# Second half of a head's solve, its output and its output norm moved into the levels of the following step

**Profile.** The page is one execution under the profiler, slowest core; times in us unless marked ns, Lnnn a source line. Parts: engine busy times, 40 slices in busy tenths (PEclk is TensorE's granted clock), DMA queues, the critical chain, the costliest instruction groups (busy, mean ns, idle before and its releaser), DMA issues. The chain is left out here.

```text
span 578.9 us, 25808 instructions; the slowest of 8 cores (562.8 to 578.9 us)
## 1 busy us (share of the span) xinstructions
PE 486.1 (84%) x10834; PEld 365.1 (63%) x10834; DVE 399.8 (69%) x966; ACT 340.3 (59%) x765; POOL 306.8 (53%) x422
## 2 busy tenths in 40 slices
PE   2866778799989896989798888798898979899996
PEld 1456666566756674757575656576676747677774
DVE  4997677766697768676777678667677686955122
ACT  3456555675677565666677567566576656742410
POOL 2057575556665565555567375655566655564101
PEclk9978789796999699877999799859697998999999
DMA  8810010101010101001010101010101000000001
GB/s 236 270 38 2 1 33 4 38 4 38 3 41 4 38 3 40 3 8 35 3 40 8 34 5 39 3 38 3 40 3 39 4 7 4 8 4 7 2 2 37
DMA packets 6450, 16.96 MB, mean 29 GB/s; under 512 B 960, under 2 KB 3264, under 8 KB 5824
## 3 DMA queue, kind: packets, MB, share of 16 engines
q1 hardware_dynamic: 6336, 15.32, 8.7%
HBM read 14.79 MB, written 0.52 MB: 26 GB/s over the span
## 5 line engine op out<-in xcount | busy, mean ns | idle before, releaser
L1133 DVE SCALAR_TENSOR_TENSOR acc<-bank,sm,acc 128x510 f32<-128x510 f32 x144 | 106.7, 741 | 29.0 <-ACT acc L812 27.8
L1496 POOL TENSOR_TENSOR G<-G 128x256 f32<-128x256 f32 (+2 forms) x96 | 60.0, 625 | 115.5 <-PE bank L434 51.5
L1169 DVE TENSOR_TENSOR KQ<-KQ,G 128x512 f32<-128x512 f32 (+1 forms) x112 | 87.1, 778 | 36.2 <-PE bank L451 17.8
L1504 POOL TENSOR_TENSOR KL<-KL,G 128x256 f32<-128x256 f32 x96 | 65.2, 679 | 22.3 <-PE bank L451 22.3
L878 ACT ACTIVATE M<-bank 128x128 f32<-128x128 f32 x80 | 22.0, 275 | 76.1 <-PE bank L468 57.3
L368 PE MATMUL bank<-xh,whi 128*128 128x512 f32 x96 | 49.9, 520 | 4.9 <-DVE acc L1133 4.3
L1514 POOL TENSOR_TENSOR osq<-osq,qsq 128x512 f32<-128x512 f32 x16 | 20.5, 1284 | 62.9 <-ACT osq L955 62.9
L468 PEld LDWEIGHTS bank<-Tm,L 32*32 32x32 f32 x2048 | 23.4, 108 | 33.1 <-issue 31.5
L942 ACT ACTIVATE U<-bank,b 128x128 f32<-128x128 f32 x64 | 20.0, 364 | 35.0 <-PE bank L540 18.5
L468 PE MATMUL bank<-Tm,L 32*32 32x32 f32 x2048 | 30.5, 195 | 11.2 <-DVE Tm L1224 7.0
L369 PE MATMUL bank<-xl,whi 128*128 128x512 f32 x96 | 39.8, 415 | 0.0
(11 more groups left out here) (165 smaller groups left out, 1290.9 us busy)
## 6 DMA issues: line engine op xcount, KB each, us to landing
wraw<-wh_dram SPq DMA_DIRECT2D x16, 448.0 KB, 3.3
wo<-wo_dram SPq DMA_DIRECT2D x1, 2048.0 KB, 21.0
slots<-wup_dram SPq DMA_DIRECT2D x1, 1024.0 KB, 10.6
slots<-wgt_dram SPq DMA_DIRECT2D x1, 1024.0 KB, 12.7
slots<-wdn_dram SPq DMA_DIRECT2D x1, 1024.0 KB, 15.4
wgb<-wgb_dram SPq DMA_DIRECT2D x16, 64.0 KB, 1.9
xt<-x_dram SPq DMA_DIRECT2D x1, 512.0 KB, 4.1
out_dram<-xt SPq DMA_DIRECT2D x2, 256.0 KB, 2.0
```

Of the source, the lines that this page charges most:

```text
L1133: STT(a, s, sm[:, c0 + 3 - j:c0 + 4 - j], a, ALU.mult, ALU.add).then_inc(S[f"cv{j}_{n}"], 1)
L1169: TT2(o, o, g, ALU.mult).then_inc(S[f"kq{2 * h}"], 1)
L1496: GT(G[2 * h][:, :].unsqueeze(2), g2[:, :, 0, :], g2[:, :, 1, :], ALU.mult)
L1504: GT(o, s, g, ALU.mult).then_inc(S[f"kl{2 * h}"], 1)
```

**Timings so far.**

| | before |
|---|---|
| time, median of 2 runs | 577.82 us (576.19 to 579.45) |
| profiled execution: time; span of the slowest core | 580.7 us; 578.9 us |
| spans of the 8 cores | 562.8 to 578.9 us |
| TensorE matmul busy | 486.1 us, 84% |
| VectorE busy | 399.8 us, 69% |
| ScalarE busy | 340.3 us, 59% |
| GpSimd busy | 306.8 us, 53% |

**Task.**

```python
def step(S, inp):
    qt, kt, vt, gt, bt = inp
    S = S * gt[..., None]
    pred = jnp.einsum('bhk,bhkv->bhv', kt, S)
    delta = (vt - pred) * bt[..., None]
    S = S + kt[..., None] * delta[:, :, None, :]
    o = jnp.einsum('bhk,bhkv->bhv', qt, S)
    return (S, o)
...
normed = o * jax.lax.rsqrt(jnp.mean(o * o, -1, keepdims=True) + EPS) * norm_w
o = normed * jax.nn.sigmoid(g2)
o = o.reshape(Bn, Tn, H * DV).astype(hidden_states.dtype)
return o @ Wo
```

**Change tried.** In the tail of a step, `solve_x`, `solve_1` and `output` of head b, with ScalarE's second solve copy and square, VectorE's `cross` and `gate_out`, and GpSimd's `out_squares`, are taken out. They run one step later, for the same head (now d), at levels 2, 4, 8 and 16. The norm (`out_norms`, `scales`) moves from level 2 to behind level 32 and 64, and `spread` and `scale_out` to the end of the step. `solve_x` and `solve_1` write to `bS` and not `bM`; the joined corner of the inverse goes to `bT`. A third buffer holds the squares of the queries. The drain is reordered likewise.

```diff
--- before.py
+++ after.py
@@ -168,7 +168,7 @@
         nh = sb("nh", [P, NC])
         mb = sb("mb", [P, NLEV, NC, BHALF])
-        qsq = [sb(f"qsq{p}", [P, TOK]) for p in range(2)]
+        qsq = [sb(f"qsq{i}", [P, TOK]) for i in range(3)]
         b2 = sb("b2", [P, HEADS, NC])
         L = [sb(f"L{p}", [P, NLEV, NC, SB]) for p in range(2)]
         LT32 = [sb(f"LT32_{p}", [P, NC, SB]) for p in range(2)]
@@ -277,6 +277,12 @@
                 if u.n > 1:
                     eng.wait_ge(S[n], value(n, u.n - 2))
+        def oldest(eng, u, *names):
+
+            for n in names:
+                if u.n > 2:
+                    eng.wait_ge(S[n], value(n, u.n - 3))
+
         def pipeline(step):
@@ -464,6 +470,8 @@
                 constant_wait(pe)
                 now(pe, u, f"ev{h}", f"t{h // 2}_ok")
+                if h == 2:
+                    before(pe, u, "u0_ok")
                 for c, _, rows in quarters():
                     last = mm(bM[rows, c * SB:(c + 1) * SB], L[p][rows, LEVELS.index(h), c, :], Tm[rows, c, :],
                               start=True, stop=True)
@@ -490,14 +498,11 @@
             def inv_t32(u):
                 now(pe, u, "m32_ok", "s16_ok")
-                if u.h == 0:
-                    pe.wait_ge(S["res_ok"], 2)
-                before(pe, u, "og_ok")
                 for c, _, first_rows, second_rows in joins():
                     whole = Tx[second_rows, c, second_rows]
                     if first_rows.start == 0:
                         mm(bT[second_rows, c * SB:(c + 1) * SB], whole, M[second_rows, c, :], start=True, stop=True)
-                    last = mm(bS[first_rows, c * SB:(c + 1) * SB], M[second_rows, c, :], whole, start=True, stop=True)
+                    last = mm(bT[first_rows, (NC + c) * SB:(NC + c + 1) * SB], M[second_rows, c, :], whole, start=True, stop=True)
                 last.then_inc(S["t32_mm"], 1)
             def inv_m64(u, p):
@@ -528,8 +533,11 @@
             def solve_x(u, p):
                 now(pe, u, "u0_ok", "ax_ok")
+                before(pe, u, "og_ok")
+                if u.h == 0:
+                    pe.wait_ge(S["res_ok"], 2)
                 for b in range(NB):
-                    last = mm(bM[:, (2 + b) * P:(3 + b) * P], AXc[p][:, b, 0:P], U[:, 2 * b, :],
+                    last = mm(bS[:, b * P:(b + 1) * P], AXc[p][:, b, 0:P], U[:, 2 * b, :],
                               start=True, stop=True)
                 last.then_inc(S["x_mm"], 1)
@@ -537,7 +545,7 @@
                 now(pe, u, "r_ok")
                 for b in range(NB):
-                    last = mm(bM[:, b * P:(b + 1) * P], Tx[:, 2 * b + 1, :], R[:, b, :], start=True, stop=True)
+                    last = mm(bS[:, (2 + b) * P:(3 + b) * P], Tx[:, 2 * b + 1, :], R[:, b, :], start=True, stop=True)
                 last.then_inc(S["u1_mm"], 1)
             def output(u, p):
@@ -594,18 +602,22 @@
                         dense(fill[h][0])
                         level_outputs(a.h, "before lv2")
                     level32(a) if h == 32 else level(a, h)
-                    if d and h == 2:
-                        out_norms(d)
                     if h > 2:
                         dense(fill[h][0])
+                    if d and h == 2:
+                        solve_x(d, p)
                     if d and h == 4:
-                        spread(d)
+                        solve_1(d)
+                    if d and h == 8:
+                        output(d, p)
                     spare(a.h, h)
                     level_outputs(a.h, f"m{h}")
                     if b:
                         inv_t32(b) if h == 32 else inv_t(b, h)
                     dense(fill[h][1])
                     level_outputs(a.h, f"t{h}")
+                if d:
+                    out_norms(d)
                 if b:
                     inv_m64(b, 1 - p)
                 if a:
@@ -621,19 +633,15 @@
                 if c:
                     key_norms(c)
                     diagonal(c)
-                if b:
-                    solve_x(b, 1 - p)
                 if c:
                     level(c, 1)
                 spare(a.h, 128)
                 level_outputs(a.h, "x")
-                if b:
-                    solve_1(b)
+                if d:
+                    spread(d)
                 level_outputs(a.h, "u1")
                 if e:
                     proj_g(e, p)
-                if b:
-                    output(b, 1 - p)
                 if a.h == HEADS - 2:
                     outputs({"o": EARLY_OUTPUTS}, "o")
@@ -768,18 +776,22 @@
             gate2(b, None)
             for h in INVERSE:
                 inv_m32(b, 1) if h == 32 else inv_m(b, 1, h)
+                outputs(INVERSE_OUTPUTS, f"m{h}")
                 if h == 2:
-                    out_norms(d)
+                    solve_x(d, 0)
                 if h == 4:
-                    spread(d)
-                outputs(INVERSE_OUTPUTS, f"m{h}")
+                    solve_1(d)
+                if h == 8:
+                    output(d, 0)
                 inv_t32(b) if h == 32 else inv_t(b, h)
                 outputs(INVERSE_OUTPUTS, f"t{h}")
+            out_norms(d)
             inv_m64(b, 1)
             outputs(INVERSE_OUTPUTS, "m64")
             inv_t64(b)
             solve_0(b, 1)
             outputs(INVERSE_OUTPUTS, "u0")
+            spread(d)
             solve_x(b, 1)
             outputs(INVERSE_OUTPUTS, "x")
             solve_1(b)
@@ -858,11 +870,11 @@
                 before(act, u, "ssk_mm")
                 A(ksq[:, :], kq[:, 0, :], ACT.Square).then_inc(S["ksq_ok"], 1)
-            def query_squares(u, p):
+            def query_squares(u):
                 now(act, u, "silu_q")
-                older(act, u, "st_mm")
-                A(qsq[p][:, :], kq[:, 1, :], ACT.Square, scale=Q_WEIGHT)
+                oldest(act, u, "st_mm")
+                A(qsq[u.h % 3][:, :], kq[:, 1, :], ACT.Square, scale=Q_WEIGHT)
             def v_norm(u, p):
@@ -939,7 +951,8 @@
                     before(act, u, "o_mm")
                 for b in range(NB):
                     c = 2 * b + part
-                    last = A(U[:, c, :], bM[:, b * P:(b + 1) * P], ACT.Copy, scale=b2[:, u.h, c:c + 1])
+                    src = bM[:, b * P:(b + 1) * P] if part == 0 else bS[:, (2 + b) * P:(3 + b) * P]
+                    last = A(U[:, c, :], src, ACT.Copy, scale=b2[:, u.h, c:c + 1])
                 last.then_inc(S[f"u{part}_ok"], 1)
             def gate2(u):
@@ -973,6 +986,8 @@
                     tap(c, "k")
                 if b:
                     inv_m(b, 4)
+                if d:
+                    solve(d, p, 1)
                 if c and a.h > 0:
                     gate_exp(c)
                     gate_ln(c)
@@ -983,7 +998,9 @@
                     tap(c, "q")
                 if b:
                     inv_m(b, 8)
-                query_squares(a, p)
+                query_squares(a)
+                if d:
+                    out_sq(d)
                 spare(a.h, 8)
                 if b:
                     inv_m(b, 16)
@@ -1023,13 +1040,9 @@
                     solve(b, 1 - p, 0)
                 level128(a, p)
                 v_norm(a, p)
-                if b:
-                    solve(b, 1 - p, 1)
                 queries(a, p)
                 if c:
                     odd_keys(c)
-                if b:
-                    out_sq(b)
             def spare(i, at):
@@ -1108,9 +1121,14 @@
             first_parts(gu)
             first_head(gu, first)
             b, d = pipeline(step)
-            gate2(b)
             for h in INVERSE:
                 inv_m(b, h)
+                if h == 4:
+                    solve(d, 0, 1)
+                if h == 8:
+                    out_sq(d)
+                if h == 16:
+                    gate2(b)
             half_chunks(b)
             inv_m64(b)
             inv_t64(b)
@@ -1239,7 +1257,7 @@
                 nc.vector.tensor_copy(Tm64[SB:H, :, 0:SB], bT[SB:H, 0:NC * SB].rearrange("p (c s) -> p c s", c=NC))\
                     .then_inc(S["t32_ok"], 1)
                 for _, _, r, t in joins()[0:2]:
-                    last = nc.vector.tensor_copy(Tx[r, :, t], bS[r, 0:NC * SB].rearrange("p (c s) -> p c s", c=NC))
+                    last = nc.vector.tensor_copy(Tx[r, :, t], bT[r, NC * SB:2 * NC * SB].rearrange("p (c s) -> p c s", c=NC))
                 last.then_inc(S["s32_ok"], 1)
             def cross(u, p):
@@ -1247,7 +1265,7 @@
                 now(ve, u, "x_mm")
                 before(ve, u, "u1_mm")
                 TT2(R[:, :, :], Vn[p][:, :, :].rearrange("p (b two) v -> p b two v", two=2)[:, :, 1, :],
-                    bM[:, 2 * P:4 * P].rearrange("p (b v) -> p b v", b=NB), ALU.subtract).then_inc(S["r_ok"], 1)
+                    bS[:, 0:2 * P].rearrange("p (b v) -> p b v", b=NB), ALU.subtract).then_inc(S["r_ok"], 1)
             def gate_out(u):
@@ -1279,37 +1297,37 @@
                 for h in INVERSE:
```

(41 more changed lines are left out.)

**Estimate beforehand.** TensorE's program order was taken to bound the steady steps. About 0.9 us gained (0.38 + 0.25 + 0.3) less some 0.4 us lost left 0.5 us a step, 7 us over 14 steps: 571 us, from 560 to 582.

**Effect.** Run time went down by 3.0%.

The changed kernel took 560.88 us (median of 11 runs, 558.41 to 565.07) against 580.06 us of the kernel before on the same chip (median of 10, 576.19 to 586.77). The ratio is 0.9698, with a 95% interval of 0.9659 to 0.9738: 3.0% faster, 17.5 us.

A forecast was written before the change was run, and what follows sets the result against it.

The forecast's parts named there:

- The wait for the sum of squares, 0.38 us a step, goes: TensorE's wait for GpSimd's sum of squares goes, the output being squared several levels ahead of its norm: 0.38 us a step gained.
- The key convolutions start about 1 us earlier: A shorter queue on VectorE, with two waits off TensorE gone, lets the key convolutions start about 1 us earlier.
- That takes half of TensorE's 0.6 us wait for the update of the inverse: Earlier key convolutions halve TensorE's 0.6 us a step wait for VectorE's update of the inverse: 0.3 us gained.
- It takes most of the 0.3 us wait for a convolution: Earlier key convolutions take most of TensorE's 0.3 us a step wait for a convolution: 0.25 us gained.
- The gate product on VectorE costs 0.4 us: The 0.69 us gate product, between levels 16 and 32 ahead of the joined-inverse copy, shows some 0.4 us a step.
- VectorE's 2.39 us multiplication of level 32: The 2.39 us multiplication beside the gate product, behind TensorE's 7.2 us of waiting for the joined inverse, should stay as frequent.
- The drain costs nothing: In the drain the moved products fill a queue that was full already, so 0 was put.
- The rival in which ScalarE's second copy of the solution: That copy delays the next inverse copy, the gate product the joined inverse: 0.8 us a step lost, 589 us; slower 0.10.

**Why the prediction was right in direction, and short by more than half.**

Forecast were 571 us, from 560 to 582, with 0.63 on a change within 2% and 0.27 on more; measured were 560.88 us, 3.0% faster. The direction held; the gain was 17.5 us and not 7. That the time lies just inside the range is partly luck: more was gained than the sum had, and more was lost, and the two worked against each other.

The main cause of the outcome is the order on GpSimd, not on TensorE. In the kernel before, GpSimd's copy of 16 small columns of per-head constants stood behind its 1.28 us sum of squares, which waited for ScalarE's square of the output. All of the next head's gate reads, taps and key convolutions hung on that copy, and through VectorE's queue so did TensorE's inverse at levels 8 and 16. With the copy put first in the kernel before, and nothing else changed, it took 565.8 us against 579.5 us (ratio 0.978, by its interval 7 to 18 us). With the copy held back in the changed kernel the whole gain went (576.1 us, ratio 0.999).

- **The wait for the sum of squares, 0.38 us a step, goes.** Right: 0.38 us before, none after.
- **The key convolutions start about 1 us earlier.** Right in mechanism, too small: VectorE's wait ahead of them went from 2.1 us to 0.4 us a step.
- **That takes half of TensorE's 0.6 us wait for the update of the inverse (VectorE's addition of a level's product).** Mis-sized: the wait went from 0.61 us to nothing.
- **It takes most of the 0.3 us wait for a convolution.** Failed: 0.25 us before, 0.29 us after. The wait for the value projection went, but the first key projection of the next step now comes early and waits for the last convolution (up to 0.7 us in the trace).
- **The gate product on VectorE costs 0.4 us, and VectorE's 2.39 us multiplication of level 32, behind which TensorE waits for the joined corner of the inverse, stays as frequent.** Failed. Over 88 steps of eight cores this multiplication ran beside GpSimd's split of the next weights in 51% of the steps before and in 86% after; beside it the changed kernel's takes 2.09 us on the mean, without it 0.69 us. TensorE's wait behind it grew from 0.96 to 1.71 us a step, about 10 us over 14 steps (an estimate). With the split moved ahead of the overlap, and the gate product left where the change put it, the wait was 0.48 us and the kernel took 548.2 us, so the gate product by itself was not the price. It is not the only thing that brings the overlap about either: with the columns put first in the kernel before, and no gate product moved, the wait was already 1.38 us and the share 72%. Where the multiplication started 0.2 to 0.5 us ahead of the split, in the kernel before, the split took 2.53 us and not its 2.08 us, and the multiplication 0.78 to 1.11 us. The 305 convolutions of the changed kernel that started well inside a GpSimd `tensor_tensor`, with one of their inputs in PSUM, took 0.74 us as they do alone. The Trainium skill, "SBUF — State Buffer", section "Who interferes with whom", says that a VectorE instruction with two inputs in SBUF contends with a GpSimd instruction that reads SBUF, and that the order of issue decides which one waits. The trace agrees in both points.
- **The drain costs nothing.** Slightly wrong: from the first solve product of head 14 to the end it takes 43.8 us against 42.6 us, on the mean of the eight cores.
- **Not in the sum: TensorE's stalls and its matmul time.** TensorE's waits that nothing in the profile releases fell by 0.50 us a step, and another 0.69 us a step of matmul time went, less than 0.2 us of it by a higher clock (an estimate: 0.37 us a step less of it ran at 1.2 GHz, where the gate's matmul takes 2.08 us against 1.13 us at 2.4 GHz). Moving the solve moves everything behind it in TensorE's stream. That such a move counts was shown in the kernel before: shifted by 40 small matmuls whose result is not used it took 569.0 us (ratio 0.986), shifted by 64 it took 582.4 us (1.006).

The sum was 0.5 us a step, and 1.42 us was measured. The step that failed was the size of what the earlier convolutions bring to TensorE, with the stalls and the matmul time missing beside it; the loss at the joined inverse, 0.75 us where 0.4 us was put, was larger too and had another cause. The rival in which ScalarE's second copy of the solution, waiting for its product, holds up the next inverse copy did not come: ScalarE waits 14.4 us in 11 times for that product from 180 to 480 us, but at level 8 TensorE's wait for ScalarE is not among the changed kernel's waits.

Two things stay open. How much of the 17.5 us is due to the stalls' new places in the changed kernel itself was not measured: no run put them back there, and there the savings and the overlap's loss work against each other (with the columns held back they cancel). And why the granted clock over the steps rises from 0.898 to 0.931 when the stream is shifted by 40 matmuls was not settled; with it the matmul time at 1.2 GHz falls from 5.84 to 3.81 us a step, and 0.73 us of the 1.08 us a step that this run gained are matmul time, only 0.35 us waits.

**What to carry to other kernels.**

Before a large move, follow the queue of the slackest engine: a copy of under 1 us behind a sum that waits for another engine held three engines up, and putting it first in the old kernel alone brought 12.5 us, where the whole change brought 17.5 us. When work is moved onto an engine, look what will then run beside its neighbour on GpSimd; the forecast of an overlap is a forecast of the order of two starts, here some 0.6 us apart. A change of TensorE's program of over 10,000 matmuls should be timed with a second, shifted copy before one or two per cent are credited to its order.

**What the runs showed of the hardware that was not expected.**

TensorE stalls at fixed places of its instruction stream, the same on all eight cores, mostly in the middle of a group of matmuls (88 of 104 stalls of over 0.3 us). Counted in its instructions (10,834 matmul passes, as many weight loads and 637 semaphore waits in the kernel before), the stalls of over 0.3 us inside the steps stand 256 instructions, or a multiple of it, apart, within two. In the kernel before all 104 of them leave a remainder of 187 to 189 when their place is divided by 256, and so do all 71 of the changed kernel, all 94 of the one shifted by 40 matmuls (160 instructions) and all 102 of the one shifted by 64 (256 instructions). With the columns held back in the changed kernel there are others besides. So the stalls keep to the stream's blocks of 256 and not to the work, and a shift moves other work onto these places: the run shifted by 256 instructions had its stalls and its time back, while that shifted by 160 gained 1.4%.

The instruction queue's packets have 16 KB (87 of them make 1.43 MB on the page; 88 with 256 instructions more). In each of the 24 stalls of over 1.5 us inside the steps of the kernel before such a packet is under way, though they are under way in 16 to 17% of a core's span only; in the 80 stalls of 0.3 to 1.5 us none is. The Trainium skill, "Advanced Engine Details and Errata", section "ISA Cache", gives 16 KB or 256 instructions as the size of a cache line. The distances and the packets agree. That the stall is the fetch of the next block was not shown directly, and the shorter stalls, with no packet under way, leave room for another cause at the same places. Why 104 of the 463 block ends in these steps of eight cores stall and the others do not was not tried.
